# Two transformer layers with cross-attention and routed experts: bias added in place for four batches, tail rescheduled, 71 tiles, last sum in eighths

**Trace summary.** One profiled execution on the slowest core, in us unless ns is written; L12 is line 12 of the kernel. 1 busy time (PEld: TensorE's weight loads), 2 busy tenths in 40 slices (PEclk: granted clock), 3 DMA queues, 4 the chain that ended last, 5 costly groups with the idle time before them and its releaser, 6 DMA issues.

```text
span 845.1 us, 21355 instructions
## 1 busy us (share of the span) xinstructions
PE 695.9 (82%) x5758; PEld 534.0 (63%) x5758; DVE 624.2 (74%) x1989; ACT 493.9 (58%) x1297; POOL 428.4 (51%) x535
## 2 busy tenths in 40 slices
PE   4999999988229999999974898899998608999960
PEld 2556665655129999999972555455554407999960
DVE  6668888997778877777767759888898773555536
ACT  3367777765516666666653346577775715666644
POOL 5535666776733333433342224367767662666650
PEclk9599999997759999999995559999998957999995
DMA  7678776564621222111106555556555322333329
GB/s 203 198 207 204 214 225 203 161 170 137 190 66 51 67 76 55 56 55 53 51 27 203 147 158 155 154 162 194 167 151 141 101 67 61 84 86 87 90 62 287
DMA packets 95055, 110.42 MB, mean 131 GB/s; under 512 B 13367, under 2 KB 70007, under 8 KB 94583
## 3 DMA queue, kind: packets, MB, share of 16 engines
q1 hardware_dynamic: 84414, 85.11, 36.3%
q0 software_dynamic: 9984, 23.41, 8.9%
q10 hardware_dynamic: 544, 0.53, 0.4%
HBM read 61.63 MB, written 47.88 MB: 130 GB/s over the span
## 4 chain that ended last, share of the span: by engine, by line
PE 66%; DVE 14%; issue 7%; POOL 5%; ACT 4%; DMA 3%; ACTq 1%; SPq 0%; DVEq 0%; POOLq 0%
PE bank L1460 16%; PE bank L1475 11%; PE bank L661 7%; PE bank L647 6%; PE bank L1482 6%; PE bank L668 5%; DVE MX_L L1019 5%; POOL sorted_rows L542 4%; PE bank L630 2%; PE bank L617 2%; PE bank L1466 2%; PE bank L689 2%; ACT E_L L862 2%; PE bank L636 2%; PE bank L625 1%
## 5 line engine op out<-in xcount | busy, mean ns | idle before, releaser
L1427 POOL DMA_INDIRECT results<-Y_F,index x144 | 139.3, 967 | 185.2 <-ACT Y_F L1508 142.3
L1019 DVE TENSOR_REDUCE MX_L<-bank 128x4 f32<-128x512 f32 x256 | 164.4, 684 | 52.1 <-PE bank L647 51.0
L862 ACT ACTIVATE E_L<-bank 128x512 f32<-128x512 f32 x256 | 138.5, 593 | 56.5 <-PE bank L661 55.5
L542 POOL DMA_INDIRECT sorted_rows<-XN,IDX_L x128 | 129.4, 1011 | 40.1 <-issue 32.5
L1475 PE MATMUL bank<-dw_L,HT_F 102*128 (+2 forms) x864 | 121.4, 276 | 2.6 <-ACT HT_F L1513 2.6
L1475 PEld LDWEIGHTS bank<-dw_L,HT_F 102*128 102x128 f32 (+2 forms) x864 | 108.3, 192 | 7.0 <-issue 3.6
L1460 PE MATMUL bank<-w_high_L,XH_F 128*128 x288 | 105.5, 366 | 2.3 <-DVE XL_F L1533 1.4
L661 PE MATMUL bank<-QD,KC 97*128 97x512 f32 x256 | 100.7, 477 | 2.0 <-ACT E_L L862 1.3
L647 PE MATMUL bank<-BIG 32*128 32x512 f32 x256 | 71.3, 549 | 30.4 <-DVE MX_L L1019 16.5
L1460 PE MATMUL bank<-w_high_L,XL_F 128*128 x288 | 92.6, 322 | 0.0
L1460 PE MATMUL bank<-w_low_L,XH_F 128*128 x288 | 92.4, 321 | 0.0
(11 more groups left out here) (191 smaller groups left out, 1461.7 us busy)
## 6 DMA issues: line engine op xcount, KB each, us to landing
k_rows_L<-BIG SPq DMA_DIRECT2D x48, 256.0 KB, 4.0
KC<-k_rows_L SPq DMA_DIRECT2D x16, 768.0 KB, 6.2
q_rows_L<-BIG SPq DMA_DIRECT2D x48, 256.0 KB
QD<-q_rows_L SPq DMA_DIRECT2D x128, 96.0 KB
XG_F<-sorted_rows SPq DMA_DIRECT2D x144, 65.0 KB
R_last<-results SPq DMA_DIRECT2D x4, 1024.0 KB, 9.8
R<-results SPq DMA_DIRECT2D x7, 512.0 KB, 4.5
bias<-in_L_biasB SPq DMA_DIRECT2D x1, 3264.0 KB
```

The source lines that it names most:

```text
L542: pool.indirect_dma_start(sorted_rows[layer], bass.IndirectOffsetOnAxis(IDX[:, choice, b:b + 1], 0), XN2[:, b, :], None).then_inc(scattere ...
L862: nc.scalar.activation(E[:, g, :, :], by_head(bank_st[g % 2][:]), ACT.Exp, scale=scale).then_inc(exp_done, 1)
L1019: V.tensor_reduce(MX[:, n % 2, QUADS * g:QUADS * g + QUADS], by_head(bank_s[g % 2][:]), AX_X, ALU.max, negate=True).then_inc(max_done, 1)
L1427: pool.indirect_dma_start(results[layer], bass.IndirectOffsetOnAxis(index[:, n:n + 1], 0), Y[:, n % 4, :], None).then_inc(y_out[n % 4], 16)
```

**Starting point.**

- median of 3 runs: 856.54 us (853.47 to 857.96)
- profiled execution, its own time: 846.88 us
- its span: 845.1 us
- PE busy: 695.9 us, 82%
- DVE busy: 624.2 us, 74%
- ACT busy: 493.9 us, 58%
- POOL busy: 428.4 us, 51%

**Computes.**

```python
x = x + attention(layernorm(x), ctx) @ Wo.T + bo        # L0: scale 1/sqrt(128)
h = layernorm(x); w = softmax(h @ gate.T + gate_b)       # top 2 of 8 experts, renormalised
x = x + sum_over_top2(w_e * (silu((h@gp_e.T + gb_e) * (h@up_e.T + ub_e)) @ down_e.T + db_e))
x = x + attention(layernorm(x), ctx) @ Wo.T + bo        # L1: scale 1/sqrt(8)
h = layernorm(x); w = softmax(h @ wg.T)
x = x + sum_over_top2(w_e * ((silu(h@w1_e.T) * (h@w3_e.T)) @ w2_e.T))
```

**Modification.**

- The output bias is added to four batches at once on GpSimd, in place in `X`; VectorE's residual then reads `X` instead of `XB`.
- In the drain the last groups' stages, the scatters and the copies of normalised rows move to other steps; the last two batches' scatters are inside the steps. The ranks of the groups in the drain go to another PSUM bank, `bank_c`, with semaphores of their own.
- Half of the low weights (the four-expert parts 0 and 1) is made by TensorE as `ident * w_low - ident * w_high` in PSUM, one expert at a time, and copied out by ScalarE; VectorE keeps the other half. The copies of the high part move from steps 33 to 36 to steps 35 and 36.
- The experts go over 71 tiles instead of 72.
- The last sum goes in eighths instead of quarters, and the second addition of an eighth comes behind the first of the next.

```diff
-            S = SUBTILES
+            S = TILES
-            HIGH_AT, LOW_AT = (B + 1, B + 2, B + 3, B + 4), (B + 5, B + 6)
+            HIGH_AT = {B + 3: (0,), B + 4: (1, 2, 3)}
+            LOW_AT = {B + 5: range(0, EXPERTS // 2), B + 6: range(EXPERTS // 2, EXPERTS)}
-                return {21: (28, 29, 29, 30), 23: (30, 31, 31, 32), 25: (32, 32, 33, 34), 27: (34, 34, 35, 36), 29: (36, 36, 37, 38),
-                        31: (38, 38, 38, 39)}[e]
+                return {21: (28, 29, 29, 30), 23: (30, 31, 31, 32), 25: (32, 32, 32, 33), 27: (34, 34, 34, 35), 29: (36, 36, 36, 37),
+                        31: (37, 37, 37, 38)}[e]
...
-                late = {28: (14, 16), 29: (15, 17), 30: (18, 19), 31: (20, 21), 33: (22, 23), 35: (24, 25), 37: (26, 27), 39: (28, 29)}
+                late = {28: (14, 16), 29: (15, 17), 30: (18, 19), 31: (20, 21), 32: (22, 23), 34: (24, 25), 36: (26,), 37: (27,), 38: (28, 29),
+                        39: (30, 31)}
...
+            def biased_at(n):
+                return 0 if n == 5 else n // CHUNK if n % CHUNK == 2 and CHUNK < n < B else None
...
+                def add_bias(k):
+                    if k == 0:
+                        pool.wait_ge(bias_ready, 1)
+                        pool.wait_ge(folded_ready, 2)
+                    pool.wait_ge(xn_ready, 1 + CHUNK * k)
+                    pool.wait_ge(x_done, x_count(read_at(k)))
+                    part = slice(CHUNK * k, CHUNK * k + CHUNK)
+                    nc.gpsimd.tensor_tensor(X[:, part, :], X[:, part, :], bo[:].unsqueeze(1).to_broadcast([P, CHUNK, LONG]),
+                                            ALU.add).then_inc(x_biased, 1)
...
-                    if is_batch(n - 5):
-                        if n == 5:
-                            pool.wait_ge(bias_ready, 1)
-                            pool.wait_ge(folded_ready, 2)
-                        pool.wait_ge(x_done, x_count(n - 2) + 1 if n > 6 else x_count(n - 1))
-                        nc.gpsimd.tensor_tensor(XB[:, n % 2, :], X[:, n - 5, :], bo[:], ALU.add).then_inc(xb_ready, 1)
...
+                    if biased_at(n) is not None:
+                        add_bias(biased_at(n))
...
+                def low_weights(e):        
+                    if e == 0:
+                        pe.wait_ge(max_done, 4 * B)
+                    pe.wait_ge(high_ready, 2 * e // EXPERTS + 1)
+                    need(pe, low_read, e - 1)
+                    nc.tensor.matmul(bank_s[e % 2][:, 0:WEIGHTS], ident[:], w_low[:, 0, e, :].bitcast(F32), start=True, stop=False)
+                    nc.tensor.matmul(bank_s[e % 2][:, 0:WEIGHTS], negative[:], w_high[:, 0, e, :], start=False, stop=True).then_inc(low_done, 1)
...
+                def low_part(e):        
+                    act.wait_ge(low_done, e + 1)
+                    nc.scalar.activation(w_low[:, 0, e, :], bank_s[e % 2][:, 0:WEIGHTS], ACT.Copy).then_inc(low_read, 1)
...
                 def residual(k):
-                    dve.wait_ge(xb_ready, k + 1)
-                    return V.tensor_tensor(X[:, k, :], bank_x[:, 2 * P:2 * P + LONG], XB[:, (k + 1) % 2, :], ALU.add)
+                    dve.wait_ge(x_biased, k // CHUNK + 1)
+                    return V.tensor_tensor(X[:, k, :], bank_x[:, 2 * P:2 * P + LONG], X[:, k, :], ALU.add)
...
-                    if n in LOW_AT:
-                        low_weights(LOW_AT.index(n))
...
-                for i in range(4):
-                    sp.dma_start(R[:, quarter(i), :, :], rows[:, quarter(i), :, :]).then_inc(landed[i], 16)
+                for i in range(B // CHUNK):
+                    sp.dma_start(R[:, part(i), :, :], rows[:, part(i), :, :]).then_inc(landed[i][0], 16)
...
+                def add_second(i):
+                    dve.wait_ge(first_done, i + 1)
+                    dve.wait_ge(scaled, i + 1)
+                    nc.vector.tensor_tensor(X[:, part(i), 0:D], X[:, part(i), 0:D], R[:, part(i), 1, :], ALU.add).then_inc(sum_done, 1)
```

More of the change, by code:

```diff
@@ L47, in build_program @@
     SUBTILES = 2 * B + EXPERTS
+    TILES = SUBTILES - 1
     TRASH = 2 * TOKENS
@@ L70, in build_program @@
         ident = sb("ident", [P, P])
+        negative = ctx.enter_context(nc.sbuf_tensor("negative", [P, P], F32R))
         mean = sb("mean", [P, B])
@@ L109, in build_program @@
         zeroed, mask_low = ctx.enter_context(nc.semaphore("ident_zeroed")), ctx.enter_context(nc.semaphore("mask_low"))
-        drawn, spread, padded, pads_out = (ctx.enter_context(nc.semaphore(name)) for name in ("drawn", "spread", "padded", "pads_out"))
+        drawn, spread, pads_out = (ctx.enter_context(nc.semaphore(name)) for name in ("drawn", "spread", "pads_out"))
         def constants(pool, ident_ready, ones_ready, mask_ready):
@@ L188, in attention @@
             XT = isb("XT", [D, CHUNK, P])
-            XB = isb("XB", [P, 2, LONG])
             OS = isb("OS", [P, 2, 2, P])
@@ L250, in attention @@
             stats_done, aggr_done, eps_done, rstd_ready, std_ready = sem("stats_done"), sem("aggr_done"), sem("eps_done"), sem("rstd_ready"), sem("std_ready")
-            centred, xn_ready, khd_ready, xb_ready = sem("centred"), sem("xn_ready"), sem("khd_ready"), sem("xb_ready")
+            xn_ready, khd_ready, x_biased = sem("xn_ready"), sem("khd_ready"), sem("x_biased")
             ct_done, k_done, xt_done, q_done, v_done = sem("ct_done"), sem("k_done"), sem("xt_done"), sem("q_done"), sem("v_done")
@@ L269, in attention @@
             table, high_ready, shifted = sem("table"), sem("high_ready"), sem("shifted")
+            ranks_done, ranks_read, low_done, low_read = sem("ranks_done"), sem("ranks_read"), sem("low_done"), sem("low_read")
             SHIFTED, PR, Z = shifts
@@ L279, in attention @@
             PICK_OPS = FIRST + 16
-            HIGH_AT, LOW_AT = (B + 1, B + 2, B + 3, B + 4), (B + 5, B + 6)
+            HIGH_AT = {B + 3: (0,), B + 4: (1, 2, 3)}
+            LOW_AT = {B + 5: range(0, EXPERTS // 2), B + 6: range(EXPERTS // 2, EXPERTS)}
+            WEIGHTS = w_low.shape[3]
             def stage_steps(batches):
@@ L304, in uses_x_bank @@
                 rows = is_batch(n - 6) or reads_xt(n) is not None
-                ranks = len(groups_at(n, 3)) > 0
-                return int(rows) + int(ranks) if n > B else int(rows or ranks)
+                return int(rows or (n < B and len(groups_at(n, 3)) > 0))
             def x_count(n):
                 return sum(uses_x_bank(k) for k in range(n + 1))
+            LATE = [g for g, batches in enumerate(PICKS) if stage_steps(batches)[3] >= B]
             def made_at(n):
                 late = {25: (14, 15), 26: (16, 17), 28: (18, 19), 29: (20,), 30: (21,), 31: (22,), 32: (23,), 33: (24, 25), 35: (26, 27),
-                        37: (28, 29), 39: (30, 31)}
+                        37: (28, 29), 38: (30, 31)}
                 if n in late:
@@ L322, in scattered_at, with read_at @@
                 return (n - 14,) if n in range(14, 28) else ()
+            def biased_at(n):
+                return 0 if n == 5 else n // CHUNK if n % CHUNK == 2 and CHUNK < n < B else None
+            def read_at(c):
+                return 1 if c == 0 else CHUNK * (c - 1) + 2
             def raised_at(n):
-                late = {32: 25, 34: 27, 36: 29, 38: 31}
+                late = {32: 25, 34: 27, 36: 29, 37: 31}
                 e = late[n] if n in late else n - 7
@@ L463, in on_sync @@
                     for i in range(4):
-                        sp.wait_ge(y_outs[0][i], 16 * SUBTILES // 4)
+                        sp.wait_ge(y_outs[0][i], 16 * ((TILES + 3 - i) // 4))
                     load_results(0)
@@ L599, in on_gpsimd @@
                         scatter(b)
-                for b in (30, 31):
-                    scatter(b)
             def on_tensor(pe):
@@ L696, in rank @@
                         pe.wait_ge(spread, 1)
-                    nc.tensor.matmul(bank_x[:, 400:400 + size], not_earlier[:], CH[g % 2][:, 0:size], start=True, stop=False)
-                    nc.tensor.matmul(bank_x[:, 400:400 + size], ones_16[:], CHI[g % 2][:, 0:size], start=False, stop=True)
+                    bank = bank_c if g in LATE else bank_x
+                    if g in LATE:
+                        pe.wait_ge(v_ready, NCH)
+                        need(pe, ranks_read, LATE.index(g))
+                    nc.tensor.matmul(bank[:, 400:400 + size], not_earlier[:], CH[g % 2][:, 0:size], start=True, stop=False)
+                    nc.tensor.matmul(bank[:, 400:400 + size], ones_16[:], CHI[g % 2][:, 0:size], start=False, stop=True)
                     last = CHI[g % 2][:, 0:size].rearrange("p (e b) -> p e b", e=EXPERTS)[:, :, len(PICKS[g]) - 1]
-                    return nc.tensor.matmul(bank_x[:, 464:464 + EXPERTS], ones_16[:], last, start=True, stop=True)
+                    return nc.tensor.matmul(bank[:, 464:464 + EXPERTS], ones_16[:], last, start=True, stop=True)
                 def project(k):
@@ L758, in on_tensor @@
```

(76 more changed lines are left out.)

**Outcome.** Run time stayed within half a per cent, up by 0.45%.

| | before | after |
|---|---|---|
| median of 42 runs each | 850.54 us (840.79 to 860.75) | 854.74 us (845.09 to 863.22) |
| ratio after / before | | 1.0045 [1.0023, 1.0066] |
| mean of these runs | 851.0 us | 854.5 us |
| profiled execution, its span | 846.88, 845.1 us | 843.46, 841.7 us |
| granted TensorE clock, mean of the profiled execution | 0.883 | 0.885 |

The kernel became slower by 0.45%. The prediction subtracted from 856.54 us, the median of the three runs of before known then; over 42 runs before has 850.54.

The account below looks back on a forecast made before the run. The prediction took TensorE and VectorE to set the attention loop's pace, GpSimd's scatters layer 0's drain and TensorE the experts; 4 + 3 + 4.4 + 3 = 14.4 us off 856.5 gave 842 us, between 835 and 849.

Parts of the forecast that it names:

- the drains: End of each layer's attention: shorter by 4 us in layer 0 and 3 us in layer 1.
- the bias additions: Layer 0's drain: three additions of 0.48 us between GpSimd's scatters now lie earlier, taking 1.4 us off.
- has room: Attention loop: TensorE and VectorE set the pace and GpSimd has room; no loop cost entered the sum.
- The strongest rival: Two attention loops: residual waits for the longer addition, up to 1.9 us sixteen times, 31 us, 873 us; slower: chance 0.03.
- the stretched scatters: Layer 0's drain: two scatters slowed beside VectorE's low-weight subtractions, about 2.4 us together, which leave the stretch.
- TensorE's low weights: Drains: 12 to 16 us for eight experts, little cost if fitting the idle drain; otherwise both gains lost, 849 us.
- The tiles: Experts' stages, bound by TensorE: one of 72 tiles fewer saves 2.75 + 1.7, so 4.4 us.
- The last sum: Kernel's end: half-size pieces start about 3 us earlier, last store half as long, loads' total unchanged; 3 us saved.

**Why the prediction was wrong.**

The forecast was 842 us, 14.4 us less than 856.54; measured were 854.74 against 850.54 us, ratio 1.0045 [1.0023, 1.0066]. The starting point, a median of three runs, was 6 us too high; from 850.54 the same sum gives 836 us.

**The main cause: the addition of the bias to four batches at once on GpSimd stops VectorE in the attention loops.** With that part alone returned to one batch at a time, the rest of the change ran at 846.37 us, ratio 0.9947 [0.9895, 0.9998]. Put alone into the kernel before, it made it slower: 863.53 us, ratio 1.0159 [1.0104, 1.0215]. With the addition left out of the changed kernel, signals and waits kept, the ratio was 0.998 [0.9944, 1.0017] (mean 844.0 against 852.3 us of before, where the changed kernel's mean was 854.5 against 851.0). By the means the part costs some 7 us by the first (+3.5 against -3.5 us beside the mean of before) and 12 to 13 us by the others; by the ratios 8, 14 and 6 us. Forecast and outcome lie 18.6 us apart (14.4 less against 4.2 more); the rest is for the larger part the drains, which gave less than counted.

**How it costs.** The addition takes 1.35 us and stands on GpSimd right behind a head split of 1.06 us, the multiplication of the keys by a mask for each head. Beside them VectorE's PLACE, a product of two small SBUF tables, has an entry of 2.74 us instead of 0.2, and ends 0.09 us after GpSimd's second operation; three times in each layer. Behind it are the maxima that TensorE needs for its next scores. The steps of the attention loop concerned take 6.66, 6.70 and 8.04 us instead of 6.24, 6.26 and 5.87: 3.0 us for each layer. Steps 18 to 26, which hold all three, took 54.4 to 55.1 us together in both layers of the two kernels with the addition in this place, and 51.4 to 52.0 us in both layers of the six others, the one with all but the addition among them. Moving the additions by two steps shortened PLACE (1.45 us at most) but held another VectorE operation for 2.02 us, which ended together with the addition again: it is the meeting of the two engines, not this one place. The Trainium skill, page "SBUF — State Buffer", section "Who interferes with whom", says that a VectorE instruction with two SBUF inputs contends with a GpSimd instruction that reads SBUF, because its second input comes through a read interface that the two share, and calls the port pair that they share an exclusive lock. The trace agrees in that PLACE and CC, with two SBUF inputs, lengthen beside GpSimd (2.74 and 1.61 us) and the maxima, read from PSUM, do not (1.28 us for two). It goes beyond it in two points: PLACE was kept out by two operations of GpSimd in a row, and a cast with a single SBUF input lengthened as well (1.30 us).

**A second price, of the clock.** In a held step 26 TensorE did the same 61 instructions in 8.04 us instead of 5.87. The eight traces have two such loops each. In eight of the sixteen loops step 26 took 6.7 to 8.6 us, and in six of these the granted clock fell to 0.50 (1.2 GHz) late in that step or in the next; in all eight loops in which it took 5.9 the clock held 1.00 until the step of batch 30. Where it fell, steps 27 and 28 took 12.9 to 17.8 us together, and 10.4 to 10.7 where it did not. One of the six falls is in the kernel without the addition, where a head split alone made the step 6.83 us. The order of events is shown; that the thinner work lowers the clock is inferred from it, and two held loops did without a fall. Falls elsewhere cover this price in the sum: the first eight steps of a layer alone took 49.5 to 60.1 us, with the addition or without.

**The step of the prediction that failed** is that the bias additions were counted only where they left: "which now lie earlier: 1.4 us" off the drain. Where they arrived they were given no price, since GpSimd "has room" there. Its idle time was real, but its operations take something that VectorE, which sets the pace, needs too. What the runs showed in its place is 3.0 us for each layer's loop, 6 us in all, and the clock on top. The trace of before had shown the meeting: a cast of 1.30 us, 0.2 when alone, that ends with the head split, and scatters of 1.86 and 2.53 us beside VectorE's subtractions, the second of which the prediction itself used.
```profile
166.05 1.30 DVE L1193 CAST IDX_L<-SL_L 128x8 int32<-128x8 f32 x1
...
225.95 1.84 DVE L1091 TENSOR_TENSOR w_low_L<-w_low_L,w_high_L 128x1632 fp32r<-128x1632 f32 x1
...
232.35 1.84 DVE L1091 TENSOR_TENSOR w_low_L<-w_low_L,w_high_L 128x1632 fp32r<-128x1632 f32 x1
```
```profile
166.26 1.05 POOL L550 TENSOR_TENSOR BIG<-BIG,head_mask 128x512 fp32r<-128x512 f32 x1
...
226.77 1.86 POOL L542 DMA_INDIRECT sorted_rows<-XN,IDX_L  x1 [0.30 <-issue]
```

**The strongest rival** was a residual waiting for the addition. Its sign came true and its mechanism did not. The group of lines for the residual in the changed kernel (busy us, mean ns, idle before it and what ended it):
```profile
L1241 DVE TENSOR_TENSOR X<-bank,X 128x136 f32<-128x136 f32 x64 | 18.6, 291 | 5.8 <-PE bank L726 4.9 <-PE bank L719 0.8
```
Of its 5.8 us of idle time 5.7 were ended by TensorE and none that the row names by GpSimd. The addition does come early enough for its reader; it hurts operations that have nothing to do with it.

**The drains**, the ends of the two layers' attention in which the last groups are chosen and scattered, were to give 7 us. In the profiled execution they gave 3.1 and 2.0 us. But the new drain with the old additions took 41.3 and 41.4 us in layer 0 in two kernels, where kernels with the old drain took 41.4 to 42.0. With the additions left out it took 40.7, and only the two kernels with the new drain and the four-batch additions in place fell to 38.8 and 37.9; why is not shown. The new drain alone had a ratio of 0.9981 [0.9935, 1.0026], though a mean 6.4 us lower; its own size stays open between about 1 us, as its trace has it, and 6. Two of its terms failed in any case. Three bias additions, 1.4 us, were to leave the chain that ends last; that chain held one, of 0.48 us. And the stretched scatters were to go with VectorE's subtractions: VectorE kept half of the low weights, 3.62 us, and now the last scatter of all is stretched to 2.49 us beside them. Three copies of the high weights in a row put 4.35 us of ScalarE on the chain, which the prediction had not counted.

**TensorE's low weights** were to cost little if they "fit the idle drain": roughly right. In layer 0 they ran from 225.55 to 235.77 us, 10.2 us where 12 to 16 were estimated. The ranks of the last group waited 2.09 us for TensorE, on a path where GpSimd was behind anyway.

**The tiles** were to give 2.75 and 1.7 us; the experts' stages of all traces, sorted by 72 and 71 tiles, differ by 2.7 and 2.2 us. **The last sum** was to give 3 us and gave 2.0: the first piece is ready earlier (idle time of ScalarE 6.71 instead of 8.74 us), and after it the pace is that of the loads (waits up to 1.13 us). With only tiles and last sum changed the kernel took 840.22 us, ratio 0.9855 [0.979, 0.992]; the means differ by 7.8 us and the ratio makes it 12; the traces account for 6.9 of them.

What stays open: the tiles and sum alone (mean -7.8 us) and the drain alone (-6.4) together are more than both at once (-3.5); each has an uncertainty of 3 to 6 us, and single runs of one kernel differ by more than any of these parts.

**What to carry to other kernels.**

Before work is gathered into larger operations on GpSimd, look at which VectorE operations will lie beside them, and price them too: an engine that has time to spare can still stop its neighbour, and here one long operation behind another held it longer than four short ones spread out. In the profile this shows as one operation whose mean grew at the same shape (PLACE: 198 to 821 ns); look for its longest entry and for what ends with it. A sum of gains on other stages is worth little until the stage into which work was moved has a term of its own.

**What of the hardware was not expected.**

- A VectorE operation recorded as begun 0.30 us ahead of GpSimd's head split ended only after the addition behind it: 2.74 us beside 1.06 and 1.35 us back to back. In all six places it was 2.72 to 2.74 us. In each of them a scatter was still running on GpSimd when the entry began; in before the same operation took 0.23 us beside a scatter. The trace doesn't show at which moment within its entry VectorE was held.
- The hold reaches tiny operations: 1.61 us for 128x16, 2.02 us for 128x2, both about 0.15 to 0.18 us when alone. The longer one began while a scatter was running and ended with the addition.
- In the other direction GpSimd's scatter is stretched beside VectorE's subtraction of two SBUF tiles of 128x1632: 2.49 us instead of 0.97. All 22 scatters of the eight traces that were stretched to 1.4 us or more beside such a subtraction, in either layer, ended 0.83 to 0.84 us after a subtraction did; the 1.86 and 2.53 us of before are two of them.
- The profiled execution of the slower kernel was the shorter one (843.46 against 846.88 us); single executions of a kernel spread over 2.4% here, with mean granted clocks from 0.86 to 0.89.
